# Weighted bands made by VectorE and ScalarE, last map in two halves, first operands of the ranking stage stacked by three queues

## The diff under test

The plan now interleaves attention products, the steps in which VectorE weights a band (`attend`) and those in which ScalarE rounds it (`round`); VectorE instead of GpSimd takes the remainder. The scaled upper bands (`upper`) move behind the maps 1 and 2 of `wcb`, whose products now go in halves everywhere, not in a half and two quarters. SyncE issues half of the side copies. VectorE does GpSimd's quarters of the first half of the inverse transform; GpSimd's lookup tables move to the start of the kernel. `cst` is rounded by VectorE in one pass over 96 partitions (the factor 2 is folded into the variance as 0.25), and the first turn's `yst` is filled by VectorE, ScalarE and SyncE's DMAs, with one semaphore for each block. The square of the lower bands is taken after `whf`, not after the first half of `wcb`.

```diff
-WCB_PIECES = (0, 2, 3)
+WCB_PIECES = (0, 1)
...
-    for m in range(3):
-        plan += attention(m)
-    plan += [("wside", m) for m in range(3)]
-    plan += map_of(1) + map_of(2) + high_bands(0) + high_bands(1) + high_bands(2) + [("upperlow",)]
+    plan += attention(0) + [("attend", 0), ("round", 0, 0)]
+    plan += attention(1) + [("attend", 1), ("round", 0, 1), ("round", 1, 0)]
+    plan += attention(2) + [("round", 1, 1), ("wside", 0), ("attend", 2), ("round", 2, 0), ("round", 2, 1)]
+    plan += [("wside", 1), ("wside", 2)]
+    plan += map_of(1) + map_of(2) + [("upper",)]
+    plan += high_bands(0) + high_bands(1) + high_bands(2) + [("upperlow",)]
...
+        WHOLE_BY_DMA, LOW_BY_DMA, LOW_BY_ACT = (1, 2, 3), (1,), (2, 3)
+
+        def first_whole_done(eng, g):
+
+            eng.wait_ge(s_first_whole[g], 16 if g in WHOLE_BY_DMA else 1)
+
+        def first_low_done(eng, g):
+
+            eng.wait_ge(s_first_low[g], 16 if g in LOW_BY_DMA else 1)
...
+            def first_parts():
+
+                def one(part, g, src, done):
+                    sp.dma_start(yst[part * CH:(part + 1) * CH, 0, g].bitcast(F32).rearrange("p w n -> p (w n)"),
+                                 src[g * CH:(g + 1) * CH, 0]).then_inc(done, 16)
+
+                sp.wait_ge(s_yc, 1)
+                one(2, 1, yc, s_first_whole[1])
+                sp.wait_ge(s_yl, 1)
+                one(1, 1, f32(yl[:, :].rearrange("p s w n -> p s (w n)")), s_first_low[1])
+                for g in (2, 3):
+                    one(2, g, yc, s_first_whole[g])
...
+                for m in range(3):
+                    if step == ("wside", m):
+                        sp.wait_ge(s_phf, 2 * m + 2)
+                        sp.wait_ge(s_phflow, 2 * m + 2)
+                        map_sides(sp, m, phf[m], SIDES[0:1])
                 if i in PAGE_AFTER:
                     raw_page(PAGE_AFTER[i] + NR + 2)
+            first_parts()
...
-                        pe.wait_ge(s_ysth, 2)
-                        pe.wait_ge(s_low0, 1)
                         pe.wait_ge(s_veps[1], 1)
                         pe.wait_ge(s_parts, 1)
-                        pe.wait_ge(s_high, 2)
                         pe.wait_ge(s_codelow, 1)
...
+                if j == 0:
+                    pe.wait_ge(s_first_high, g + 1)
+                    first_whole_done(pe, g)
+                    first_low_done(pe, g)
...
-            def code_parts():
-                hh, lo = slice(0, 2 * CH), slice(2 * CH, 3 * CH)
-                act.wait_ge(s_scale2, 1)
-                nc.scalar.activation(chigh[lo, :], cb4[lo, :], ACT.Identity, scale=scale2[lo, :]).then_inc(s_high, 1)
-                nc.scalar.activation(cst[hh, :], cb4[hh, :], ACT.Identity, scale=scale2[hh, :]).then_inc(s_high, 1)
+            def rounded(m, half):
+
+                act.wait_ge(s_attend, 2 * m + half + 1)
+                nc.scalar.copy(own(phf[m][0], half), br[m][:, PIECES[half], :]).then_inc(s_phf, 1)
...
+            def stack_low():
+
+                act.wait_ge(s_yl, 1)
+                for g in LOW_BY_ACT:
+                    nc.scalar.copy(yst[CH:2 * CH, 0, g].rearrange("p w n -> p (w n)"),
+                                   f32(yl[g * CH:(g + 1) * CH, 0].rearrange("p w n -> p (w n)")))\
+                        .then_inc(s_first_low[g], 1)
...
             def weighted_side(m):
-                act.wait_ge(s_phf, 2 * m + 2)
                 act.wait_ge(s_phflow, 2 * m + 2)
-                map_sides(act, m, phf[m])
+                map_sides(act, m, phf[m], SIDES[1:])
...
+                elif step[0] == "round":
+                    rounded(step[1], step[2])
...
             high(0)
             stack_high()
-            code_parts()
             high(1)
+            stack_low()
...
             def attend(m, half):
 
                 js = PIECES[half]
-
-                def weighted(dst):
-                    return nc.vector.scalar_tensor_tensor(out=dst, in0=raw(BANDS[m])[:, js], scalar=scale1[:, :],
-                                                          in1=br[m][:, js, :], op0=ALU.mult, op1=ALU.mult)
-
                 dve.wait_ge(s_free, GROUP["wca", m, half] + 1)
-                weighted(own(phf[m][0], half)).then_inc(s_phf, 1)
-                weighted(br[m][:, js, :]).then_inc(s_attend, 1)
+                nc.vector.scalar_tensor_tensor(out=br[m][:, js, :], in0=raw(BANDS[m])[:, js], scalar=scale1[:, :],
+                                               in1=br[m][:, js, :], op0=ALU.mult, op1=ALU.mult).then_inc(s_attend, 1)
+
+            def weighted_low(m, half):
+
+                js = PIECES[half]
+                dve.wait_ge(s_attend, 2 * m + half + 1)
+                dve.wait_ge(s_phf, 2 * m + half + 1)
+                nc.vector.tensor_tensor(own(phf[m][1], half), br[m][:, js, :], f32(own(phf[m][0], half)), ALU.subtract)\
+                    .then_inc(s_phflow, 1)
...
-                for q in range(js.start // QUARTER, js.stop // QUARTER):
-                    t = nc.vector.bn_stats(st2[:, q, :], raw(LL)[:, q * QUARTER:(q + 1) * QUARTER])
-                t.then_inc(s_dl, 1)
+                nc.vector.bn_stats(st2[:, half, :], low).then_inc(s_dl, 1)
...
+                dve.wait_ge(s_yc, 1)
+                nc.vector.tensor_copy(yst[2 * CH:3 * CH, 0, 0].rearrange("p w n -> p (w n)"), yc[0:CH, 0])\
+                    .then_inc(s_first_whole[0], 1)
+                dve.wait_ge(s_yh, 1)
+                nc.vector.tensor_tensor(yl[:, 0].rearrange("p w n -> p (w n)"), yc[:, 0],
+                                        f32(yh[:, 0].rearrange("p w n -> p (w n)")), ALU.subtract).then_inc(s_yl, 1)
                 dve.wait_ge(s_var[1], 1)
-                nc.vector.tensor_scalar_add(veps[1][:, :], score[0][:, 1:2], GN_EPS).then_inc(s_veps[1], 1)
-                first_stack(2, yc, s_yc).then_inc(s_ysth, 1)
+                nc.vector.tensor_scalar(veps[1][:, :], score[0][:, 1:2], GN_EPS, 0.25, ALU.add, ALU.mult)\
+                    .then_inc(s_veps[1], 1)
+                dve.wait_ge(s_yl, 1)
+                nc.vector.tensor_copy(yst[CH:2 * CH, 0, 0].rearrange("p w n -> p (w n)"),
+                                      f32(yl[0:CH, 0].rearrange("p w n -> p (w n)"))).then_inc(s_first_low[0], 1)
+                every, lo = slice(0, 3 * CH), slice(2 * CH, 3 * CH)
                 dve.wait_ge(s_rstd[1], 1)
-                nc.vector.tensor_scalar_mul(scale2[:, :], rstd[1][:, :], 2.0).then_inc(s_scale2, 1)
-                first_stack(1, f32(yl[:, :].rearrange("p s w n -> p s (w n)")), s_yl).then_inc(s_low0, 1)
-                dve.wait_ge(s_scale2, 1)
-                lo = slice(2 * CH, 3 * CH)
-                dve.wait_ge(s_high, 1)
+                nc.vector.tensor_scalar_mul(cst[every, :], cb4[every, :], scale2[every, :]).then_inc(s_codehigh, 1)
+                dve.wait_ge(s_codehigh, 1)
                 nc.vector.scalar_tensor_tensor(out=cst[lo, :], in0=cb4[lo, :], scalar=scale2[lo, :],
-                                               in1=f32(chigh[lo, :]), op0=ALU.mult, op1=ALU.subtract)\
+                                               in1=f32(cst[lo, :]), op0=ALU.mult, op1=ALU.subtract)\
                     .then_inc(s_codelow, 1)
-
-            def first_stack(part, src, ready):
-
-                dve.wait_ge(ready, 1)
-                for g in range(BLK):
-                    t = nc.vector.tensor_copy(yst[part * CH:(part + 1) * CH, 0, g].rearrange("p w n -> p (w n)"),
-                                              src[g * CH:(g + 1) * CH, 0])
-                return t
...
+                elif step[0] == "attend":
+                    m = step[1]
+                    attend(m, 0)
+                    attend(m, 1)
+                    weighted_low(m, 0)
+                    weighted_low(m, 1)
+                elif step[0] == "upper":
+                    upper()
                 elif step[0] == "upperlow":
                     upper_low()
-                for m in range(3):
-                    for half in range(2):
-                        if SPAN["wca", m, half][1] == i:
-                            attend(m, half)
-                if i == SPAN["wca", 2, 1][1]:
-                    upper()
                 for half in WCB_PIECES:
                     if i == SPAN["wcb", half][1]:
                         lower_bands(half)
                         if half == 0:
                             dve.wait_ge(s_lowsq, 1)
                             spread(dve, nc.vector, 0)
-                        elif half == 2:
                             quarter(dve, nc.vector, 0, LL)
+                            quarter(dve, nc.vector, 0, LH)
+                            other_quarters(dve, nc.vector, 0)
...
-            def weighted_low(m, half):
-                js = PIECES[half]
-                pool.wait_ge(s_phf, 2 * m + half + 1)
-                pool.wait_ge(s_attend, 2 * m + half + 1)
```

(44 more changed lines are left out.)

## The program it belongs to

```python
LL, LH, HL, HH = _dwt_haar(x)                 # x normalized per channel first
hf = concat([LH, HL, HH])
... # three conv branches, then three dilated convs, giving y
alpha = sigmoid(conv1x1(y, wca, bca))         # 3 * 32 channels
phf = alpha * hf                              # the weighted bands
z = conv3x3(concat([LL, phf]), wcb, bcb)
z = batchnorm(z)
pLL = z * sigmoid(z)
phf2 = conv1x1(phf, whf, bhf)
x = x + idwt_haar(pLL, phf2, HL, HH)
# second layer: per-channel normalization, nearest of 512 codes of 32 channels
xf = norm(x).reshape(-1, 32)
x = x + codebook[argmin(|c|^2 - 2 * xf @ codebook.T)]
```

## Where the time went without the edit

| what | value |
|---|---|
| time, median of 3 | 361.69 us |
| the profiled execution: its time / its span | 361.13 / 359.3 us |
| PE, DVE, ACT, POOL busy over the span | 85, 75, 42, 42% |
| first product that reads a weighted band | 162.5 us |
| last product of `wcb` ends | 193.83 us |
| first score tile of the ranking stage | 203.8 us |
| DVE's share of the chain that ended last / PE's | 47 / 31% |

### One profiled run, no edit

One profiled execution on the slowest core, in us unless ns is written; L12 is line 12 of the kernel. 1 busy time (PEld: TensorE's weight loads), 2 busy tenths in 40 slices (PEclk: granted clock), 3 DMA queues, 4 the chain that ended last, 5 costly groups with the idle time before them and its releaser, 6 DMA issues.

```text
span 359.3 us, 4455 instructions; the slowest of 8 cores (356.5 to 359.3 us)
## 1 busy us (share of the span) xinstructions
PE 305.2 (85%) x1302; PEld 209.3 (58%) x1310; DVE 269.9 (75%) x613; ACT 150.5 (42%) x281; POOL 151.9 (42%) x177
## 2 busy tenths in 40 slices
PE   7989999999999999999795479778787878778771
PEld 4877777777777787777585334434343434344420
DVE  4977226533176287889929789999999999999971
ACT  2850020610032033341113756666666666665351
POOL 1710000000000000006844498777777777777682
PEclk9999999999999999999988557898969697988868
DMA  7615994443103104124500013343435343435122
GB/s 154 177 39 141 230 233 96 78 81 95 44 16 73 44 26 109 44 56 91 116 22 2 11 52 58 61 78 64 78 58 77 61 75 60 76 57 73 12 23 48
DMA packets 32520, 26.84 MB, mean 75 GB/s; under 512 B 17392, under 2 KB 28784, under 8 KB 32496
## 3 DMA queue, kind: packets, MB, share of 16 engines
q1 hardware_dynamic: 21714, 22.04, 25.8%
q0 software_dynamic: 9216, 1.05, 6.4%
q10 hardware_dynamic: 1566, 3.47, 3.6%
HBM read 11.02 MB, written 2.10 MB: 37 GB/s over the span
## 4 chain that ended last, share of the span: by engine, by line
DVE 47%; PE 31%; SPq 7%; issue 6%; DMA 5%; ACT 2%; POOL 0%; ACTq 0%; DVEq 0%; POOLq 0%
PE ring L971 26%; DVE top L1475 17%; DVE found L1480 5%; DVE landing L1515 5%; DVE direct L1488 4%; PE score L971 3%; SPq L737 3%; DVE landing L1394 2%; DMA outc<-in_weights 2%; DMA landing<-in_x 2%; SPq L730 2%; SPq L721 2%; DVE wring L1321 1%; DVE hfp L1326 1%; DVE hfp L1394 1%
## 5 line engine op out<-in xcount | busy, mean ns | idle before, releaser
L1475 DVE MAX8 top<-score 128x8 f32<-128x512 f32 x112 | 71.9, 675 | 1.7 <-PE score L865 1.7
L971 PE MATMUL ring<-hfp,wring 128*128 128x512 f32 x288 | 70.3, 404 | 1.1 <-ACT hfp L1206 0.5
L865 PE MATMUL score<-cst,yst 98*128 98x512 f32 x112 | 59.2, 583 | 13.7 <-DVE direct L1488 5.5
L1189 ACT ACTIVATE landing<-score,top 128x512 bf16<-128x512 f32 x80 | 54.7, 713 | 30.7 <-DVE top L1475 30.7
L971 PEld LDWEIGHTS ring<-hfp,wring 128*128 128x128 f32 x288 | 53.9, 188 | 16.6 <-issue 2.1
L1319 DVE CAST wring<-outc 128x384 fp32r<-128x384 f32 (+2 forms) x40 | 14.8, 371 | 46.3 <-DMA outc<-in_weights 28.6
L1631 POOL DMA_INDIRECT outc<-in_codebook,direct x24 | 37.5, 1564 | 15.0 <-DVE direct L1488 10.9
L865 PEld LDWEIGHTS score<-cst,yst 98*128 98x128 f32 x112 | 25.3, 233 | 31.2 <-DVE direct L1488 9.2
L1066 ACT ACTIVATE landing<-ring,prm 128x512 f32<-128x512 f32 x18 | 12.3, 688 | 68.6 <-PE ring L971 67.8
L1631 POOL DMA_INDIRECT outc<-in_codebook,third x24 | 37.2, 1552 | 7.3 <-issue 7.3
L971 PE MATMUL ring<-map,wring 128*128 128x512 f32 x116 | 31.6, 401 | 0.0
(11 more groups left out here) (181 smaller groups left out, 501.9 us busy)
## 6 DMA issues: line engine op xcount, KB each, us to landing
outc<-in_weights SPq DMA_DIRECT2D x34, 192.0 KB, 2.6
yst<-yh SPq DMA_DIRECT2D x120, 32.0 KB
hfp<-hfp SPq DMA_DIRECT2D x12, 255.0 KB, 5.6
landing<-in_x SPq DMA_DIRECT2D x8, 256.0 KB, 7.3
yst<-yl SPq DMA_DIRECT2D x60, 32.0 KB
sidep<-hfp SPq DMA_DIRECT2D x12, 127.5 KB, 2.5
sidep<-hfp ACTq DMA_DIRECT2D x12, 127.5 KB, 2.4
out<-outc ACTq DMA_DIRECT2D x5, 256.0 KB
```

The source lines that it names most:

```text
L865: nc.tensor.matmul(work_of(j, k), yst[0:KST, j % YSLOTS, g, wp], cst[0:KST, :], start=True, stop=True).then_inc(s_tile, 1)
L971: t = nc.tensor.matmul(sums[GBANK[key]][:, 0:width, :], wring[rows, p % NR, PLACE[tap, int(term == WLOW)], :], src[rows], start=(i == firs ...
L1189: nc.scalar.activation(mark_of(k), work_of(j, k), ACT.Sign, bias=top8[:, k, 0:1], scale=-1.0).then_inc(s_mark_max, 1)
L1475: nc.vector.max(top8[:, k, :], work_of(j, k)).then_inc(s_top, 1)
```

## On the chip

New time over old: 0.9817, so faster.

The changed kernel takes 355.64 us, the median of 5 runs, against 362.08 us for the kernel before beside it; the ratio is 0.9817 with a 95% interval of 0.9803 to 0.9832. It is 1.8% faster, 6.4 us by the two medians. The profiled execution took 355.85 us with a span of 354.0 us.

A forecast was written before the change was run, and what follows sets the result against it. VectorE sets the pace from the ranking stage's second turn, so time won earlier passes through. Terms 3.0 + 1.4 - 0.2 + 1.1 = 5.3 us, less 0.3, give 356.7 us, range 354.8 to 359.4.

The forecast's parts named there:

- the two places: Attention products up to the last map, and the boundary up to the second ranking turn: time was to be won there.
- give-back in the ranking stage: From the ranking stage's second turn VectorE sets the pace, unaltered; time won earlier was to pass through to the end.
- imperfect overlap: A deduction of 0.3 us from the summed gain of 5.3 us.
- The start of the last map: TensorE's 72 products from 162.5 us take 13.6 us, so the last map begins at about 176.0: 3.0 us won.
- The clock: Last map's first half, 27 products: 8.2 us at a clock of 0.80 becomes 6.8 us without the gap, 1.4 won.
- The tail: Last piece a half instead of a quarter: longer, nearly cancelled by the absence of GpSimd's interference, 0.2 us lost.
- The boundary: Aggregate to first scores: one VectorE pass rounds the codebook, 6.4 us becomes about 5.3 us, 1.1 won.
- keep up: Second turn's twelve stacking DMAs begin behind ScalarE's second high part, no longer waiting for the codebook; no separate gain counted.
- The way to slower that was named: ScalarE's rounding delays VectorE and TensorE, clock falls, tail costs 1.3 us, four DMAs delay stacking: about 363.2 us; slower 0.05.

## Looking back

### Why the prediction was right, and where its sizes were off

The forecast was 356.7 us, faster, in a range of 354.8 to 359.4 us; 355.64 us was measured. The direction, the two places and the absence of a give-back in the ranking stage were right. The sizes are told here in distances within a core's span: "band" is the start of VectorE's first weighting of a band, "last map" the start of `wcb`'s last map, "aggregate" the boundary's first statistic, and a value is the median of eight cores. The forecast's sum was 5.3 us, less 0.3 for imperfect overlap. Measured were 4.5 us from band to aggregate and 2.0 us from there to the second turn of the ranking stage, 6.5 us in all, and the mean span of the cores fell by 6.4 to 6.6 us.

**Main cause.** The main part, 4.5 us, is that VectorE's queue no longer holds up TensorE between the attention products and the last map, with what the clock lost behind that gap. Before, VectorE weighted six half bands, each in two passes of 0.74 us, of which the second took 1.58 us beside GpSimd's remainder on all but the first; then it did the upper bands in 4.8 us, and only then split the weight page that TensorE needed. Rows of the kernel before, a part of the upper bands and the split:

```profile
174.23 2.00 DVE L1406 TENSOR_TENSOR bands<-bands 128x1024 f32<-128x1024 f32 x1
...
177.77 0.44 DVE L1319 CAST wring<-outc 128x384 fp32r<-128x384 f32 x1
...
178.25 0.67 DVE L1321 TENSOR_TENSOR wring<-outc,wring 128x384 fp32r<-128x384 f32 x1
```

TensorE idled 2.3 us and began the last map 18.15 us after the band. Now it begins after 14.83 us, and TensorE is busy throughout: its own products are the limit.

**The start of the last map.** The forecast put it 3.0 us earlier, and it came 3.3 us earlier. It had counted 72 products, the number of before; with halves in place of quarters there are 54, 36 of the maps 1 and 2 and 18 of the high bands, and they keep TensorE busy for 13.1 us instead of 13.7 us. The rest, 2.8 us, was TensorE's idle time.

**Which part of the change carries it.** The prediction gave the gain to the engines and to the order together. With only VectorE's order of upper bands and page split put back, VectorE weighted the bands in 10.4 us instead of 12.2 us and did the upper bands in 3.9 instead of 4.8 us. The last map began after 15.20 us and the aggregate came after 32.28 us, against 32.13 us with the change and 36.59 us before. Over four executions its mean span was 353.3 us, 0.9 us more than with the change, so that up to 0.9 us may be lost there that the one trace does not show. With only the old engines put back, the aggregate came after 33.56 us; with these and the early upper bands, but the page still split early, after 34.41 us. So either the new engines or the new order, with the other parts of the change kept, brings most of the 4.5 us: 4.3 and 3.0 us by the traces. No run put engines, upper bands and page split back together, and the halves, SyncE's side copies and GpSimd's shorter work were not undone singly; that the three make up the whole is read from the traces of before and after.

The Trainium skill, page "SBUF — State Buffer", section "SBUF: two separate sides", says that a VectorE operation with two SBUF inputs and a GpSimd operation that reads SBUF take a shared port pair as an exclusive lock, and the later one waits. The trace agrees: the weighting of 0.74 us took 1.58 us when it started inside a GpSimd remainder of 1.47 us, and ended 0.55 us behind it.

**The clock.** The forecast held that the last map's first half, put at 8.2 us, would take 6.8 us with no gap ahead, 1.4 us won. By the eight cores it took 8.1 us before and 6.9 us after, 1.2 us won. In stretches of 2 us of the kernel before, from the last map's start (windows; columns: stretch, PE, PEld, DVE, ACT, POOL busy, clock, DMA):

```profile
179.00:181.00 2.00, 2.00 (x5) 1.62 (x6) 0.84 (x2) 0.05 (x1) 1.87 (x5) 0.50 0.37 98
181.00:183.00 2.00, 2.00 (x8) 1.54 (x7) 1.58 (x3) 0.00 (x0) 1.88 (x12) 0.72 0.00 0
183.00:185.00 2.00, 2.00 (x10) 1.56 (x9) 0.47 (x1) 0.00 (x0) 0.52 (x1) 1.00 0.00 0
```

The granted clock stood at 0.50, which is 1.2 GHz, behind the gap and rose to 1.00, 2.4 GHz. With 9 unread products in the gap of the kernel before, the half took 6.7 us at full clock and the aggregate came after 35.2 us instead of 36.6 us. The forecast did not see that only five of the eight cores lost their clock before (8.0 to 8.2 us, the other three 6.7 us), nor that with the change TensorE waits up to 0.38 us for side maps in that half. The filled gap lowered the mean span of the cores by 0.9 us, but moved the kernel's time by nothing measurable (ratio 0.9992, 0.9972 to 1.0012): the clock's part of the 4.5 us is shown on cores, not in the time. The Trainium skill, "TensorE: Matmul & The Clock Gate", section "What's actually happening", gives the clock gate two states, 1.2 and 2.4 GHz; 0.50 and 1.00 here agree, and 0.72 is the mean of a stretch with the change inside.

**The tail.** The last piece as a half instead of a quarter was put at 0.2 us lost: from the last product to the aggregate it was 3.5 us before and 3.7 us after. Right.

**The boundary: the term that was mis-sized.** The forecast took 1.1 us by the time of the first scores and let the second turn's stacking merely "keep up". The first scores came 1.3 to 1.5 us earlier, and the second turn 2.0 us earlier. Before, the twelve stacking DMAs began 6.64 us after the aggregate and were issued one by one, and TensorE waited for the last of them and VectorE for TensorE, 0.72 us before its first MAX8 of the second turn:

```profile
212.79 1.22 PE L865 MATMUL score<-cst,yst 98*128 98x512 f32 x2 [1.73 <-DMA yst<-yl]
...
213.62 0.70 DVE L1475 MAX8 top<-score 128x8 f32<-128x512 f32 x1 [0.72 <-PE score L865]
```

The change starts them 2.0 us earlier, since ScalarE no longer rounds the codebook ahead of the second high part. This was a second chain beside the first scores, and the longer one. With the old boundary put back alone, the second turn came 1.8 us later and the kernel took 358.09 us; which of its parts carries that was not tried singly. The 0.3 us given back for imperfect overlap had no ground in the rows.

The way to slower that was named, ScalarE holding up both engines, showed in one half: VectorE waits twice 0.98 us for ScalarE's rounding between the weighted bands, but the pages are ready in time, and TensorE waits for no rounding in this stage.

### What to carry to other kernels

When TensorE waits for a page, a map or an operand, follow the queue of the engine that makes it back to everything that stands ahead, and count each operation at its length beside the engine that interferes with it: a shorter queue and a better order can each bring most of the gain, so undoing one alone may show little. At a stage boundary look at two chains, the first use and the second; the one that issues many small DMAs in a row can be the longer. With eight cores, compare distances between events on all of them, and the mean span over several executions, before trusting a difference of 1 us between medians of the slowest core; where the two disagree, the question is open.

### What was unexpected of the hardware

The same gap of 2.3 us ahead of the last map lowered the granted clock on five of eight cores in one execution of the kernel before (the last map's first half took 8.0 to 8.2 us) and left it at 1.00 on three (6.7 us). With the old engines put back, a wait of 1.4 us in the middle of that map left it at 1.00 on all eight; with the early upper bands as well, a wait of 1.6 us lowered it on one core of eight, which reached the aggregate 1.5 us after the others. From the second turn to the end the even cores took 144.8 to 145.1 us and the odd ones 144.2 to 144.4 us, in both kernels. And with 9 unread products in the gap the time exceeded the longest core's span by 1.9 to 3.0 us, where it is 1.8 to 1.9 us in every execution of the kernel before.
